# Local-attention stage: token shift split and key scaling on GpSimd, query norm in the exponential, query squares taken last

## The diff under test

VectorE no longer builds the shifted input of each chunk; it copies a whole shifted sequence into `y` once, in the step of chunk 2 of the sequence before, and GpSimd splits a chunk of `y` into `hs_hi` and `hs_lo` one step ahead, for chunk 0 too. The scaled `qn` is gone: TensorE transposes the unscaled rotated queries, and the query norm enters as `scale` of the exponential and as a factor of its bias. The keys are scaled on GpSimd, which takes the inverse norms in two halves. On ScalarE the squares of the queries move from ahead of the copy of the keys to behind the squares of the keys, and wait for VectorE's rotation of the queries; that rotation no longer waits for the squares. The last sequence of each layer is unrolled on VectorE. Declarations are left out.

```diff
...
     ss = sb("ss", [P, 16])
-    rs = sb("rs", [P, 16])
+    rs = sb("rs", [P, C, 16])
     mhalf = sb("mhalf", [P, 16])
-    qn = sb("qn", [P, 2, L_INNER])
+    kn = sb("kn", [P, L_INNER])
     qT = sb("qT", [P, 4, P])
...
                 if one:
-                    pe.wait_ge(qnq_done, at + START)
+                    pe.wait_ge(sm_done, at + START)
                     pe.wait_ge(v_ev, at + START)
-                    transposes(MIX, lambda b: qn[:, 0, b * P:(b + 1) * P], [(b, b) for b in range(4)]).then_inc(tq_mm, 1)
+                    transposes(MIX, lambda b: ra[:, 0, b * P:(b + 1) * P], [(b, b) for b in range(4)]).then_inc(tq_mm, 1)
                 if now:
...
                     pe.wait_ge(tq_ev, at + START)
-                    transposes(MIX, lambda b: qn[:, 1, b * P:(b + 1) * P], [(b, b) for b in range(4)]).then_inc(tk_mm, 1)
+                    transposes(MIX, lambda b: kn[:, b * P:(b + 1) * P], [(b, b) for b in range(4)]).then_inc(tk_mm, 1)
                 if now:
...
                     for h in range(4 * half, 4 * half + 4):
-                        a = act.activation(pb[:, (c + lag) % 2, h, L_WIN + lo:], sm[:, h, lo:], ACT.Exp, bias=nmx[:, h:h + 1],
+                        a = act.activation(pb[:, (c + lag) % 2, h, L_WIN + lo:], sm[:, h, lo:], ACT.Exp, bias=nmx[:, h:h + 1], scale=rs[:, cc, h:h + 1],
                                            accum_out=psum[:, (c + lag) % 2, h:h + 1])
...
                     act.copy(qT[:, :, :], bank[:, MIX, :].rearrange("p (a b) -> p a b", a=4)).then_inc(tq_ev, 1)
-                if now:
-                    act.wait_ge(q_mm, at + 2)
-                    act.wait_ge(ss_done, at + START)
-                    act.activation(sq[:, 0, :], bank[:, Q, :], ACT.Square).then_inc(sqq_done, 1)
                 if one:
...
                     act.wait_ge(k_mm, at + 2)
-                    act.activation(sq[:, 1, :], bank[:, K, :], ACT.Square).then_inc(sq_done, 1)
+                    act.wait_ge(ss_done, at + START)
+                    act.activation(sq[:, 1, :], bank[:, K, :], ACT.Square).then_inc(sqk_done, 1)
+                    act.wait_ge(rq_done, at + 1)
+                    act.activation(sq[:, 0, :], bank[:, Q, :], ACT.Square).then_inc(sq_done, 1)
                 if three:
...
         dve.tensor_copy(cols[:, :, :], bank[:, 7, 0:NR * L_DEPTH].rearrange("p (l r) -> p l r", l=L_DEPTH)).then_inc(cols_done, 1)
...
             dve.sem_inc(x, START)
...
             sbase = l * B
+
+            def shifted_tokens(n):
+                dve.tensor_copy(y[0:64, :], xw[0:64, n, :])
+                dve.tensor_copy(y[64:P, 1:T], xw[64:P, n, 0:T - 1]).then_inc(ys_done, 1)

...
                     dve.wait_ge(m_done, at + START)
-                    dve.tensor_scalar(nmx[:, 4 * half:4 * half + 4], mx[:, 4 * half:4 * half + 4], -1.0, None, ALU.mult).then_inc(neg_done, 1)
-
-                def shift_in(c, count):
-
-                    t0, p = c * P, c % 2
-                    dve.wait_ge(v_ev, count)
-                    low, high = xw[0:64, i, t0:t0 + P], xw[64:P, i, max(t0 - 1, 0):t0 + P - 1]
-                    first = 1 if c == 0 else 0
-                    dve.tensor_copy(hs_hi[0:64, p, :], low)
-                    dve.tensor_copy(hs_hi[64:P, p, first:P], high).then_inc(hs_hi_done, 1)
-                    if c == 0:
-                        dve.memset(hs_hi[64:P, p, 0:1].bitcast(F32), 0.0)
-                        dve.memset(hs_lo[64:P, p, 0:1].bitcast(F32), 0.0)
-                    dve.wait_ge(hs_hi_done, count + 2)
-                    dve.tensor_tensor(hs_lo[0:64, p, :], low, hs_hi[0:64, p, :].bitcast(F32), ALU.subtract)
-                    dve.tensor_tensor(hs_lo[64:P, p, first:P], high, hs_hi[64:P, p, first:P].bitcast(F32), ALU.subtract).then_inc(hs_done, 1)
-
-                def scaled(qk):
-                    return dve.tensor_tensor(qn[:, qk, :].rearrange("p (h d) -> p h d", d=L_DH), ra[:, qk, :].rearrange("p (h d) -> p h d", d=L_DH),
-                                             rs[:, qk * L_HEADS:(qk + 1) * L_HEADS].unsqueeze(2).broadcast_to([P, L_HEADS, L_DH]), ALU.mult)
+                    dve.wait_ge(rs_done, at + START)
+                    part = slice(4 * half, 4 * half + 4)
+                    dve.scalar_tensor_tensor(out=nmx[:, part], in0=mx[:, part], scalar=-1.0, in1=rs[:, cc, part], op0=ALU.mult, op1=ALU.mult).then_inc(neg_done, 1)

                 if now:
-                    if c == 0:
-                        shift_in(0, at + (START - 1))
-                    dve.wait_ge(sqq_done, at + 1)
-                    dve.wait_ge(sm_done, at + START)
+                    dve.wait_ge(q_mm, at + 2)
+                    dve.wait_ge(tq_mm, at + 1)
                     dve.wait_ge(qn_done, at + START)
-                    rotate(Q, 0)
+                    rotate(Q, 0).then_inc(rq_done, 1)
+                    dve.wait_ge(sqk_done, at + 1)
+                    rotate(K, 1).then_inc(ab_done, 1)
                     dve.wait_ge(sq_done, at + (1 + START))
...
                     dve.tensor_reduce(ss[:, :], sq[:, :, :].rearrange("p t (h d) -> p (t h) d", d=L_DH), AX.X, ALU.add).then_inc(ss_done, 1)
-                    rotate(K, 1).then_inc(ab_done, 1)
                 if three:
...
                     dve.tensor_tensor(ra[:, :, :], ra[:, :, :], rb[:, :, :], ALU.add).then_inc(sm_done, 1)
-                if now and c < C - 1:
-                    shift_in(c + 1, at + START)
-                if now:
-                    dve.wait_ge(rs_done, at + (1 + START))
-                    dve.wait_ge(sm_done, at + (1 + START))
-                    dve.wait_ge(tk_mm, at + 1)
-                    scaled(0).then_inc(qnq_done, 1)
-                    scaled(1).then_inc(qn_done, 1)
                 if one:
...
                                       rsum[:, :].unsqueeze(2).broadcast_to([P, L_HEADS, L_DH]), ALU.mult).then_inc(on_done, 1)
+                if c == 2 and (not isinstance(i, int) or i + 1 < B):
+                    dve.wait_ge(hs_done, at + (2 + START))
+                    apart(dve, g)
+                    shifted_tokens(i + 1)

...
             dve.wait_ge(tabs, l + 1)
-            chunk_loop(dve, step_a, 3)
+            shifted_tokens(0)
+            chunk_loop(dve, step_a, 3, last_apart=True)
             dve.wait_ge(wb_in, (l + 1) * 48)
...
     def _(pool):
-        pool.sem_inc(rs_done, START)
+        for x in (rs_done, rsk_done, qn_done, hs_hi_done, hs_done):
+            pool.sem_inc(x, START)
         pool.wait_ge(cst_in, 32)
...

-            def step_a(i, c):
-                at = base + (i * C + c)
-                if chunk_range(i, c, 0):
-                    pool.wait_ge(ss_done, at + (1 + START))
-                    pool.wait_ge(qn_done, at + START)
-                    apart(pool, g)
-                    pool.tensor_scalar(ss[:, :], ss[:, :], EPS_NORM, None, ALU.max).then_inc(cl_done, 1)
-                    pool.wait_ge(cl_done, at + 1)
-                    pool.tensor_tensor(rs[:, :], ss[:, :], mhalf[:, :], ALU.pow).then_inc(rs_done, 1)
+            def shift_in(i, c, at):
+
+                cols_of, p = slice(c * P, (c + 1) * P), c % 2
+                if c == 0:
+                    pool.wait_ge(ys_done, sbase + i + 1)
+                pool.wait_ge(v_ev, at + (START - 1))
+                apart(pool, g)
+                pool.tensor_copy(hs_hi[:, p, :], y[:, cols_of]).then_inc(hs_hi_done, 1)
+                pool.wait_ge(hs_hi_done, at + (1 + START))
+                pool.tensor_tensor(hs_lo[:, p, :], y[:, cols_of], hs_hi[:, p, :].bitcast(F32), ALU.subtract).then_inc(hs_done, 1)
+
+            def norms(c, at):
+                pool.wait_ge(ss_done, at + (1 + START))
+                apart(pool, g)
+                pool.tensor_scalar(ss[:, :], ss[:, :], EPS_NORM, None, ALU.max).then_inc(cl_done, 1)
+                pool.wait_ge(cl_done, at + 1)
+                pool.tensor_tensor(rs[:, c, L_HEADS:], ss[:, L_HEADS:], mhalf[:, 0:L_HEADS], ALU.pow).then_inc(rsk_done, 1)
+                pool.wait_ge(rsk_done, at + (1 + START))
+                pool.wait_ge(sm_done, at + (1 + START))
+                pool.wait_ge(tk_mm, at + 1)
+                apart(pool, g)
+                pool.tensor_tensor(kn[:, :].rearrange("p (h d) -> p h d", d=L_DH), ra[:, 1, :].rearrange("p (h d) -> p h d", d=L_DH),
+                                   rs[:, c, L_HEADS:].unsqueeze(2).broadcast_to([P, L_HEADS, L_DH]), ALU.mult).then_inc(qn_done, 1)
+                pool.tensor_tensor(rs[:, c, 0:L_HEADS], ss[:, 0:L_HEADS], mhalf[:, 0:L_HEADS], ALU.pow).then_inc(rs_done, 1)

...
             pool.wait_ge(x_done, sbase + START)
-            chunk_loop(pool, step_a, 0)
+            shift_in(0, 0, base)
+            for c in range(C - 1):
+                shift_in(0, c + 1, base + (c + 1))
+                norms(c, base + c)
+            with pool.Fori(1, B) as i:
+                at = base + i * C
+                shift_in(i, 0, at)
+                norms(C - 1, at - 1)
```

(20 more changed lines are left out.)

## The computation

```python
def _layer(x, wqkv, qs, ksc, wo, ...):          # run for DEPTH = 2 layers
    h = shift_token(x)                          # upper 64 features come from the token before
    q, k, v = jnp.split(h @ wqkv, 3, axis=-1)   # 8 heads of 64
    q = l2norm(q) * qs                          # t / clip(norm(t), 1e-12), per token and head
    k = l2norm(k) * ksc
    q, k = rotary_xpos(q, k)
    o = local_attention(q, k, v)                # window 64, looks one window back; softmax over 128 keys
    x = x + o @ wo
    ...
    return x
```

## Baseline

| what | value |
| --- | --- |
| time, median of three runs | 4557.98 us (4557.89 to 4560.02) |
| the profiled execution | 4562.68 us, span 4560.8 us |
| mean granted TensorE clock | 0.951 of full speed |
| local-attention part of layer 1, 2700 to 3300 us: busy TensorE, VectorE, ScalarE, GpSimd | 568.41, 526.05, 442.68, 159.09 us of 600 |
| chunks begun in 2750 to 3250 us | 42 in 500 us |
| last squares of the second layer begin at | 4332.6 us (the first ones of the first layer at 2642.3 us) |

### One profiled run, no edit

The page is one execution under the profiler, slowest core; times in us unless marked ns, Lnnn a source line. Parts: engine busy times, 40 slices in busy tenths (PEclk is TensorE's granted clock), DMA queues, the critical chain, the costliest instruction groups (busy, mean ns, idle before and its releaser), DMA issues. The chain is left out here.

```text
span 4560.8 us, 87244 instructions
## 1 busy us (share of the span) xinstructions
PE 4000.6 (88%) x22495; PEld 2895.1 (63%) x22496; DVE 3492.3 (77%) x11665; ACT 3017.8 (66%) x6284; POOL 1423.2 (31%) x1501
## 2 busy tenths in 40 slices
PE   8999539459999999999999679999998899999987
PEld 6888426225555555555555458888885588878865
DVE  6888414448888888888888578888877788888866
ACT  2222314369898989989899657777773477777744
POOL 1222340433443334433443422222221222222212
PEclk9999769679999999999999889999999899999998
DMA  0000211100000000000000000000000000000001
GB/s 28 9 10 7 99 61 48 41 21 2 6 2 5 7 0 7 2 6 2 5 5 0 1 21 0 0 0 0 0 0 10 6 0 0 0 0 0 0 0 37
DMA packets 62149, 51.35 MB, mean 11 GB/s; under 512 B 8750, under 2 KB 54739, under 8 KB 61779
## 3 DMA queue, kind: packets, MB, share of 16 engines
q1 hardware_dynamic: 57938, 41.75, 3.0%
q0 software_dynamic: 4096, 8.40, 0.6%
HBM read 32.29 MB, written 17.83 MB: 11 GB/s over the span
## 5 line engine op out<-in xcount | busy, mean ns | idle before, releaser
L293 PE MATMUL bank<-a_hid,a_w_f 128*128 128x512 f32 x1024 | 481.2, 592 | 0.0
L887 ACT ACTIVATE l_pb<-l_sm,l_nmx 128x192 f32<-128x192 f32 (+1 forms) x1024 | 439.2, 433 | 15.8 <-DVE l_nmx L995 15.8
L350 ACT ACTIVATE a_hid<-bank,a_cols 128x512 f32<-128x512 f32 x512 | 350.4, 688 | 101.2 <-PE bank L46 99.8
L401 DVE TENSOR_SCALAR a_xn<-bank,a_mv,a_rstd 128x128 f32<-128x128 f32 x1024 | 349.9, 404 | 58.6 <-POOL a_rstd L482 50.9
L767 PE MATMUL bank<-l_vt,l_pt 128*128 128x64 f32 x2048 | 363.7, 270 | 20.8 <-ACT l_pt L897 20.8
L1135 POOL TENSOR_SCALAR l_ss<-l_ss 128x16 f32<-128x16 f32 x128 | 32.2, 252 | 1117.9 <-DVE l_ss L1025 1117.9
L1137 POOL TENSOR_TENSOR l_rs<-l_ss,l_mhalf 128x16 f32<-128x16 f32 x128 | 375.1, 2931 | 10.6
L480 POOL TENSOR_SCALAR a_ve<-a_mv 128x4 f32<-128x4 f32 x256 | 58.4, 228 | 936.6 <-DVE a_mv L75 926.8
L897 ACT COPY l_pt<-bank 128x512 f32<-128x512 f32 (+1 forms) x512 | 273.1, 533 | 75.6 <-PE bank L743 73.7
L767 PEld LDWEIGHTS bank<-l_vt,l_pt 128*128 128x128 f32 x2048 | 299.1, 191 | 27.7 <-ACT l_pt L897 25.2
L991 DVE CUSTOM_DVE_ANT_0 l_sm<-bank,l_band 128x192 f32<-128x192 f32 (+1 forms) x1024 | 287.1, 337 | 23.0 <-PE bank L752 17.7
(11 more groups left out here) (284 smaller groups left out, 11349.2 us busy)
## 6 DMA issues: line engine op xcount, KB each, us to landing
x_sorted<-nr_zeros SPq DMA_DIRECT2D x8, 576.0 KB, 5.5
ex_xin<-x_sorted SPq DMA_DIRECT2D x72, 64.0 KB, 1.8
y_sorted<-ex_yo SPq DMA_DIRECT2D x72, 64.0 KB, 1.6
l_xt<-in_L_attn_hidden_states SPq DMA_DIRECT2D x64, 64.0 KB, 1.7
a_w_f<-in_L_attn_Wf SPq DMA_DIRECT2D x16, 256.0 KB, 2.6
out_x<-n_xn SPq DMA_DIRECT2D x16, 256.0 KB, 2.3
ex_w<-in_L_ffn_W SPq DMA_DIRECT2D x8, 256.0 KB, 4.4
ex_b<-in_L_ffn_b SPq DMA_DIRECT2D x1, 2048.0 KB, 17.4
```

What stands on the lines that cost most here:

```text
L293: mm = pe.matmul(bank[:, F, :], w_f2[:, f, :], hid[:, f, :], start=(f == 0), stop=(f == FT - 1))
L350: act.activation(hid[:, f, :], bank[:, H + f % 2, :], ACT.Gelu_apprx_tanh, bias=col_f1(in_block[FF], f)).then_inc(h_done, 1)
L401: last = dve.tensor_scalar(dst[:, c, :], tiles(src)[:, c, :], mv[:, i, c, 0:1], rstd[:, i, c:c + 1], ALU.subtract, ALU.mult)
L887: a = act.activation(pb[:, (c + lag) % 2, h, L_WIN + lo:], sm[:, h, lo:], ACT.Exp, bias=nmx[:, h:h + 1], accum_out=psum[:, (c + lag) % 2, ...
```

## Forecast, written ahead of the run

The prediction took TensorE to set the pace in the local-attention part, busy 568.41 of 600 us. From 4558 us it took 46 saved at sequence heads and added 26 for the delayed copy: 4538 us, range 4500 to 4566.

## Measured

The kernel now needs 0.57% more time.

The kernel after took 4584.17 us (4580.6 to 4584.92), against 4557.93 us before (four runs of each): a ratio of 1.0057, 95% interval 1.004 to 1.0075. It is slower by about 26 us. The profiled execution took 4580.6 us, its span is 4578.6 us and its mean granted TensorE clock 0.955.

A forecast was written before the change was run, and what follows sets the result against it.

The forecast's parts named there:

- The delayed copy for the output projection: ScalarE's copy of the output, behind the moved query squares, ends 0.5 us later; TensorE stands 0.2 us in 128 chunks: 26 us.
- slower side: The delayed ScalarE chain is not absorbed: every chunk pays 0.5 us, 64 us against 46 saved, 4576 us; chance of slower 0.15.
- The saving at the head of a sequence: TensorE's 1.5 us wait for VectorE's low part of the shifted input goes at 31 of 32 sequence heads: 46 us saved.
- VectorE's relief: VectorE loses its per-chunk shift, both scalings and the wait for query squares; taken as slack, counted as nothing.
- GpSimd's load and its place off the path: GpSimd's work makes some 5.5 of 11.9 us a chunk; keys are ready over 2 us before their transposes; no cost.

## Afterwards

### Why the prediction was wrong

The forecast was 4538 us, 20 us faster, and the kernel became 26 us slower, 4584 us. The main cause is that ScalarE now reaches two of its hand-overs to TensorE later, at places where TensorE had almost no slack left: it runs longer exponentials, and the query squares stand ahead of a copy that TensorE waits for. This cost about 104 us against a saving of about 79 us: with the exponential's scale operand taken out (so that the output lacks the query norm), the query squares put back, VectorE's rotations waiting for the squares again, and everything else of the change kept, the kernel took 4479.9 us, against 4559.0 us before.

**The exponentials were counted as unchanged. This step failed.** The forecast's only cost was the move of the query squares; the scale column that the change gives to each exponential does not enter its sum, and no reason is given. Put in at the 50 us measured below, it turns the sum from 4538 to 4588 us. Giving the exponential its scale as a column in memory, one per head, makes each instruction longer. With a column of ones given to the kernel before, and nothing else changed, the 192-wide exponential went from 446 to 538 ns and the kernel from 4559.0 to 4594.4 us. In the kernel after, taking the operand out gave back 50 us, and with the squares already put back it gave 4523.3 - 4479.9 = 43 us. There are eight exponentials a chunk, so ScalarE's chain is 8 x 0.09 = 0.7 us longer; part of it fits into an idle stretch ahead of the copy of the third group of probabilities (0.70 us before, 0.42 us after), and some 0.3 to 0.4 us a chunk arrive at TensorE, as a wait ahead of the last values. The Trainium skill, page "ScalarE: Activation LUTs", section "What ACT_TABLE_LOAD costs", says that each operand given as a [128,1] pointer adds about 93 ns to an ACTIVATE; the runs agree, with 92 and 91 ns at two widths. By that rule the instruction's cost was to be had from the diff alone.

**The delayed copy for the output projection was seen, but sized at half.** The prediction had the copy end 0.15 us after the projection's old start, and took 0.2 us a chunk, 26 us. Putting the query squares back in the kernel after gave 61 us, and in the kernel without the scale operand 4533.9 - 4479.9 = 54 us: 0.42 to 0.48 us a chunk, enough by itself to turn the forecast's small gain into a small loss. Two readings were off. The copy feeds the projection's weight loads, and these had begun before its first matmul, at 3347.18 us, 0.12 us after the copy's end; the prediction measured 0.35 us of slack, to the matmul at 3347.41. And against the first matmul of the value product the copy now begins 0.61 us later (3346.47 against 3346.63 before, 3353.04 against 3352.59 after), not 0.5. The timeline shows two parts of the cost. From the first matmul of the value product to the projection took 0.78 us before (3346.63 to 3347.41) and takes 1.10 us after (3352.59 to 3353.69), which is 0.32. And the projection itself, which no longer has its first weights loaded ahead, now takes 1.16 us where it took 1.05. These are those of the fourth chunk of a sequence; the first two show the same, and in the third it is 0.54 and 0.03. The prediction left out the second part. Its slower side, a full 0.5 us a chunk and 4576 us, named the right engine and still missed the operand.

**The saving at the head of a sequence was right.** The forecast took 46 us for it. The wait for the shifted input is gone, and the first step of a sequence, from the copy of the transposed queries of its first chunk to that of its second, is 1.53 us shorter once ScalarE's delays are taken out (13.33 to 11.80), about 46 us in the 30 such steps that the trace holds.

**VectorE's relief was counted as nothing, and was worth some 16 us.** The prediction said that TensorE waits for VectorE nowhere but at the head of a sequence. With ScalarE's delays out, the third and fourth steps of a sequence are 0.24 and 0.28 us shorter than before, 0.52 x 30 = 16 us. In the kernel before, the weight loads for the query transposes that end the third step waited 0.2 us for the scaled queries in 11 of 42 chunks, and in the fourth step those for the transposes of an older output began 0.14 us after VectorE's last work on it:

```profile
PEld bank L743 <- DVE l_qn L1013: 1.8, 11, 0.2
```
```profile
3344.95 0.69 DVE L1053 TENSOR_TENSOR l_on<-bank,l_rsum 128x512 f32<-128x512 f32 x1
...
3345.78 0.42 PEld L743 LDWEIGHTS bank<-ident_sb,l_on 128*128 128x128 f32 x4 [0.51 <-issue]
```

With both ScalarE parts undone the same output is ready at 3304.55 us, and its weight loads, at 3305.92, follow those before them without a gap. This share was read from the steps and has no run of its own.

**A third saving was not seen at all.** In the kernel before, the granted TensorE clock fell at some of the waits at the head of a sequence. Two heads of sequences, one with the fall (2783 us) and one without it (2879 us): first their busy times and granted clock, then TensorE's timeline at each:

```profile
2783.00:2787.00 4.00, 3.89 (x15) 3.21 (x16) 1.35 (x3) 1.47 (x3) 0.00 (x0) 0.59 0.00 0
...
2879.00:2883.00 4.00, 3.70 (x23) 3.19 (x24) 2.07 (x4) 2.61 (x5) 0.00 (x0) 1.00 0.00 0
```
```profile
2783.11 0.79 PE L44 MATMUL bank<-l_w_qkv_lo,l_hs_hi 128*128 128x512 f32 x1 [1.54 <-DVE l_hs_lo L1010]
2783.70 0.63 PE L45 MATMUL bank<-l_w_qkv_hi,l_hs_lo 128*128 128x512 f32 x1
...
2786.26 0.42 PE L46 MATMUL bank<-l_w_qkv_hi,l_hs_hi 128*128 128x512 f32 x1
```
```profile
2879.30 0.49 PE L44 MATMUL bank<-l_w_qkv_lo,l_hs_hi 128*128 128x512 f32 x1 [1.52 <-DVE l_hs_lo L1010]
2879.64 0.40 PE L45 MATMUL bank<-l_w_qkv_hi,l_hs_lo 128*128 128x512 f32 x1
```

The mean granted clock of the first stretch is 0.59, so part of it ran at 1.2 GHz, half of full speed: the second matmul took 0.63 us instead of 0.40. Just ahead of the wait, from 2779 to 2781 us, TensorE had been busy all the time at clock 1.00. The step was 14.8 us long instead of 13.3. Of the 30 first steps in the trace 11 were such, 14.7 to 14.8 us long with a mean clock of 0.57 to 0.62 in the 4 us behind the wait; at 1.4 us each that is an estimate of 15 us. No step of this kind is left after the change. Together 46 + 16 + 15 = 77 us, against the 79 measured.

So four amounts were lacking in the sum: on the side of the cost the operand (43 to 50 us) and the rest of the squares (28 to 35 us), on the side of the saving VectorE's relief and the clock (about 31 us together). That the rest of the squares and these two savings nearly cancel, so that the operand alone seems to explain the whole miss of 46 us, is luck. So is it that the kernel without the operand took 4533.9 us, 4 us from the forecast.

**GpSimd's load and its place off the path were right.** The prediction had its new work fit into some 5.5 us of each chunk, with the keys ready in time. Its halves of the power took 1.67 and 1.64 us and the key scaling 1.04 us, 261.33 us in all of the 600 from 2700 to 3300 us, or 5.3 us a chunk, and the weight loads of TensorE waited 3.7 us for the scaled keys in the whole run. The kernel with both ScalarE parts undone keeps all this work and is the fastest measured.

### What to carry to other kernels

When one engine is nearly full and works in a fixed order, follow each producer's chain to it, not only the producer's busy share: ScalarE was busy 443 of 600 us, and still about two thirds of the 1.2 us a chunk that the change put ahead of its hand-overs landed on TensorE (0.5 us for the squares and 0.7 for the operand, against 104 us in 128 chunks). Measure the slack of a copy to the first instruction that reads it, here a weight load 0.23 us ahead of the matmul. Price an operand that is moved into an instruction that runs a thousand times as carefully as a new instruction. Keep work that fills a gap in that gap: with the query squares put back ahead of the copy of the keys, the same change took 4523.3 us, 36 us under the kernel before.

### What the runs showed of the hardware that was not expected

A column as scale costs an exponential 92 ns at 192 elements and 91 ns at 128, so between these two widths the cost goes by instruction and not by element. A wait of about 1.5 us on TensorE came with a fall of the granted clock in 11 of 30 cases (0.57 to 0.62 over the next 4 us), which cost another 1.4 us; the other 19 steps were 13.3 to 13.4 us long, at a clock of 1.00. What tells the two apart was not tried.
